# Adding the first six experts' results to batch 0's rows during the last expert

## What was changed

Batch 0's scaled rows are kept in a buffer that both stages share, and during the last expert the two results of each token are gathered and added there with their gates; a slot that belongs to the last expert reads a row of zeros instead. Stage c then gathers one row per token, the last expert's or a row of zeros, with a gate found ahead. The zero fill in stage a covers 1152 rows instead of 128. The results buffer holds one half instead of two, the late weights have five places instead of six, and stage b no longer waits for its last store; SyncE and GpSimd wait for it at the head of stage c. In stage c's prologue the first half's rows are turned and their two q products made before the second half's rows are turned.

```diff
 # stage a
-            pool.dma_start(d["ys"][TRASH:TRASH + P, :], zeros[:]).then_inc(zero_filled, 16)
+            unwritten = d["ys"][TRASH - CAP:TRASH + P, :].rearrange("(t p) c -> p t c", p=P)
+            pool.dma_start(unwritten, zeros[:].unsqueeze(1).to_broadcast([P, CAP // P + 1, C])).then_inc(zero_filled, 16)
 ...
 # stage b
-        results = sb("results", [P, TILES, C])
+        results = sb("results", [P, HTILES, C])
 ...
-        places = [... for whole in (win_raw, xs, wout_raw) for j in range(2)]
+        places = [... for whole, j in ((win_raw, 0), (win_raw, 1), (xs, 0), (wout_raw, 0), (wout_raw, 1))]
+        LATE_EXPERT = (REAL - 1) * CAP
+        TABLE_STEPS, EARLY, EARLY_SKIP = 11, 2 * TILES, 4
 ...
 # stage b, SyncE
-                    if k == 4:
+                    if k == 3:
                         sp.wait_ge(wout_split, REAL)
 ...
+            sp.dma_start(pre[:], d["x1"][0:SEQ, :].rearrange("(t p) c -> p t c", p=P)).then_inc(first_in, 16)
             body(0, False)
 ...
-            sp.wait_ge(first_in, 32)
-            sp.wait_ge(results_stored, 32 * REAL)
+            sp.wait_ge(first_in, 48)
 ...
 # stage b, GpSimd
+            pool.wait_ge(table_chain, TABLE_STEPS)
+            pool.wait_ge(bank_full, group(REAL - 2, OUT_B))
+            pool.wait_ge(results_stored, 32 * (REAL - 1))
+            for n in range(EARLY):
+                a, t = divmod(n, TILES)
+                if n >= HTILES:
+                    pool.wait_ge(early_added, n - HTILES + 1)
+                pool.indirect_dma_start(xs[:, HTILES + n % HTILES, :], None, d["ys"],
+                                        bass.IndirectOffsetOnAxis(ap=early_slots[:, a, t:t + 1], axis=0),
+                                        bounds_check=TRASH + P - 1, oob_is_err=False).then_inc(early_in[n % HTILES], 16)
 ...
 # stage b, ScalarE
+            act.wait_ge(table_chain, TABLE_STEPS)
+            for t in range(TILES):
+                last = act.activation(pre[:, t, :], pre[:, t, :], ACT.Copy, scale=first_gates[:, 2, t:t + 1])
+            last.then_inc(pre_kept, 1)
             body(REAL - 1, True)
 ...
 # stage b, VectorE
             def store_pairs(e, h, turn):
-                if not (isinstance(e, int) and e == 0):
-                    v.wait_ge(results_stored, 32 * e)
+                if not (isinstance(e, int) and e == 0 and h == 0):
+                    v.wait_ge(results_stored, 32 * e + 16 * h)
 ...
+                    if isinstance(e, int) and e == REAL - 1 and h == 0:
+                        for n in range(HTILES // 2):
+                            add_early(2 * ICH - EARLY_SKIP + HTILES // 2 * j + n)
 ...
+            def add_early(n):
+                a, t = divmod(n, TILES)
+                if n == 0:
+                    v.wait_ge(pre_kept, 1)
+                v.wait_ge(early_in[n % HTILES], 16 * (n // HTILES + 1))
+                if a:
+                    v.wait_ge(early_added, n - TILES + 1)
+                v.scalar_tensor_tensor(pre[:, t, :], xs[:, HTILES + n % HTILES, :], first_gates[:, a, t:t + 1], pre[:, t, :], ALU.mult, ALU.add).then_inc(early_added, 1)
 ...
+                        if end and ICH * h + k >= EARLY_SKIP:
+                            add_early(ICH * h + k - EARLY_SKIP)
 ...
             body(0, False)
+            find_late()
 ...
 # stage c, SyncE
+            sp.wait_ge(results_stored, 32 * REAL)
             sp.dma_start(wqT_raw, d["wqT1"].rearrange("(a p) n -> p a n", p=P)).then_inc(wqk_in, 16)
             sp.dma_start(wkT_raw, d["wkT1"].rearrange("(a p) n -> p a n", p=P)).then_inc(wqk_in, 16)
-            load_rows(0)
 ...
 # stage c, GpSimd
+            def gather_late(h):
+                for t in range(HTILES * h, HTILES * (h + 1)):
+                    rows, arrived = rows_of(0, t)
+                    pool.indirect_dma_start(rows[:, 0, :], None, d["ys"],
+                                            bass.IndirectOffsetOnAxis(ap=late_slots[:, t:t + 1], axis=0),
+                                            bounds_check=TRASH + P - 1, oob_is_err=False).then_inc(arrived, 16)
+
+            pool.wait_ge(results_stored, 32 * REAL)
+            gather_late(0)
             pool.memset(ident[:], 0.0).then_inc(consts, 1)
 ...
-            gather(0)
+            gather_late(1)
             add_bias(0)
 ...
 # stage c, ScalarE
-            for h in range(HALVES):
-                keep(0, h)
 ...
-            for t in range(TILES):
+            for t in range(HTILES):
                 norm_x2(0, t)
-            for h in range(HALVES):
-                turn_rows(h, CH * h)
+            turn_rows(0, 0)
+            for t in range(HTILES, TILES):
+                norm_x2(0, t)
             act.wait_ge(wqk_split, 6)
+            for j in range(CH):
+                act.wait_ge(v_full, v_number(0, V_AT["q", j]) + 1)
+                act.activation(q_hi[:, j, 0:HALF], ps[:, v_bank(("q", j)), :], ACT.Identity, bias=bias_u[:, j:j + 1]).then_inc(hi_done, 1)
+            turn_rows(1, 2 * CH)
 ...
 # stage c, VectorE
+            def combine_late(t):
+                place, arrived = rows_of(0, t)
+                v.wait_ge(arrived, 16)
+                v.scalar_tensor_tensor(pre[:, t, :], place[:, 0, :], late_gates[:, t:t + 1], pre[:, t, :], ALU.mult, ALU.add).then_inc(combined, 1)
+                v.wait_ge(combined, t + 1)
+                v.bn_stats(pre_stats[:, t, :], pre[:, t, :]).then_inc(pre_chain, 1)
 ...
-            v.wait_ge(consts, CONSTS)
-            add_kept(0)
 ...
-                    combine(0, t)
+                    combine_late(t)
+                if h == 1:
+                    split_rows(0, 0)
                 scale_first(h)
 ...
-            for h in range(HALVES):
-                split_rows(h, CH * h)
             v.wait_ge(wqk_split, 6)
+            for j in range(CH):
+                v.wait_ge(hi_done, CH + j + 1)
+                v.scalar_tensor_tensor(q_lo[:, j, 0:HALF], ps[:, v_bank(("q", j)), :], bias_u[:, j:j + 1], f32(q_hi[:, j, 0:HALF]), ALU.add, ALU.subtract).then_inc(v_free, 1)
+            split_rows(1, 2 * CH)
 ...
 # stage c, TensorE
-            for h in range(HALVES):
-                turn_rows(0, h, lambda c: ps[:, v_bank(("x2T", h), c), :])
+            pe.wait_ge(consts, CONSTS)
+            turn_rows(0, 0, lambda c: ps[:, v_bank(("x2T", 0), c), :])
             pe.wait_ge(wqk_split, 6)
+            pe.wait_ge(v_free, CH)
+            for p in range(CH):
+                product(pe, v_open(pe, 0, ("q", p)), [(wqk_hi[:, c, bass.ts(p, P)], wqk_lo[:, c, bass.ts(p, P)], x2T_hi[:, c, 0:HALF], x2T_lo[:, c, 0:HALF])
+                                                      for c in range(CH)]).then_inc(v_full, 1)
+            turn_rows(0, 1, lambda c: ps[:, v_bank(("x2T", 1), c), :])
             body(0, False)
```

More of the change, by code:

```diff
@@ L856, in _, with stage_b @@
             body(BATCHES + 1)
-def stage_b(nc, d, later, first_slots, first_gates, inv):
+def stage_b(nc, d, later, first_slots, first_gates, inv, pre, late, results_stored):
     EACH = 2 * ICH + HTILES // 2 + 2 * CH + HTILES // 2
@@ L885, in stage_b @@
         hT_hi, hT_lo = sb("hT_hi", [P, 2, ICH, HALF], F32R), sb("hT_lo", [P, 2, ICH, HALF], F32R)
-        results = sb("results", [P, TILES, C])
+        results = sb("results", [P, HTILES, C])
+        slot_f, early_f, late_f = (sb(n, [P, 2, TILES]) for n in ("slot_f", "early_f", "late_f"))
+        early_slots, nearest = sb("early_slots", [P, 2, TILES], U32), sb("nearest", [P, TILES])
+        late_slots, late_gates = late
         ident_done, xs_in, first_half_in, win_in, wout_in = sem("ident_done"), sem("xs_in"), sem("first_half_in"), sem("win_in"), sem("wout_in")
@@ L891, in stage_b @@
         bank_full, bank_free = sem("bank_full"), sem("bank_free")
-        later_in = [sem(f"later_in{j}") for j in range(6)]
+        later_in = [sem(f"later_in{j}") for j in range(5)]
         later_hi, later_split, first_in = sem("later_hi"), sem("later_split"), sem("first_in")
-        xsT_hi_done, hT_hi_done, results_stored = sem("xsT_hi_done"), sem("hT_hi_done"), sem("results_stored")
+        xsT_hi_done, hT_hi_done = sem("xsT_hi_done"), sem("hT_hi_done")
+        table_chain, pre_kept, early_added = sem("table_chain"), sem("pre_kept"), sem("early_added")
+        early_in = [sem(f"early_in{j}") for j in range(HTILES)]
         PIECE = 1024
@@ L903, in stage_b @@
         assert len(pieces) <= 2 * ICH
-        places = [whole[:].rearrange("p k n -> p (k n)")[:, bass.ts(j, PIECE)] for whole in (win_raw, xs, wout_raw) for j in range(2)]
+        places = [whole[:].rearrange("p k n -> p (k n)")[:, bass.ts(j, PIECE)] for whole, j in ((win_raw, 0), (win_raw, 1), (xs, 0), (wout_raw, 0), (wout_raw, 1))]
+        LATE_EXPERT = (REAL - 1) * CAP
+        TABLE_STEPS, EARLY, EARLY_SKIP = 11, 2 * TILES, 4
         def waiting(k):
@@ L950, in body @@
                     sp.dma_start(d["ys"][bass.ds(e * CAP + h * HALF, HALF), :].rearrange("(t p) c -> p t c", p=P),
```

(71 more changed lines are left out.)

## The computation

```python
x = layernorm(x + L0_attn(x))        # linear attention, 32 heads
x = layernorm(x + L0_ffn(x))         # mixture of experts, see below
x = layernorm(x + L1_attn(x))        # softmax attention within a batch
x = layernorm(x + L1_ffn(x))         # grouped routing, 8 small experts, a shared expert

# L0_ffn: 8 experts, the last one is a no-op; top 2 per token; capacity 1024 tokens per expert
h = relu(einsum('ceh,ehi->cei', inputs, experts_inter))
out = einsum('cei,eih->ceh', h, experts_out) * in_w[..., None]
combined = zeros_like(x_flat).at[used_idx].add(out.reshape(-1, hidden))
combined = combined + x_flat * (noop_w * noop_mask)[:, None]
```

## The kernel as it stood

| what | before |
| --- | --- |
| time, median of 3 runs | 2007.79 us (2006.98 to 2011.61) |
| the profiled execution's own time | 2005.36 us |
| its span in the trace | 2003.6 us |
| mean granted TensorE clock | 0.971 |
| TensorE matmul busy | 1854.1 us (93%) |
| VectorE / ScalarE / GpSimd busy | 1343.3 (67%) / 871.6 (44%) / 843.6 us (42%) |
| last matmul of stage b starts | 746.12 us |
| first transfer of stage c is issued | 750.55 us |
| gathers for batch 0 (GpSimd) | 16, from 752.71 to 773.3 us, one each 1.30 us |
| granted clock from 752 to 784 us / from 784 to 792 us | 0.50 / 0.88 |

### Profiler output for the unedited kernel

The page is one execution under the profiler, slowest core; times in us unless marked ns, Lnnn a source line. Parts: engine busy times, 40 slices in busy tenths (PEclk is TensorE's granted clock), DMA queues, the critical chain, the costliest instruction groups (busy, mean ns, idle before and its releaser), DMA issues.

```text
span 2003.6 us, 35368 instructions
## 1 busy us (share of the span) xinstructions
PE 1854.1 (93%) x11728; PEld 1620.3 (81%) x11728; DVE 1343.3 (67%) x3167; ACT 871.6 (44%) x1623; POOL 843.6 (42%) x1129
## 2 busy tenths in 40 slices
PE   7999997379999995999999999999999999999996
PEld 6888886269999984878878878878878878878885
DVE  4688887544444445786786786786786786787664
ACT  3444554233333334445445445445445445444443
POOL 4257677421111005156156156156156156155054
PEclk9999999689999996999999999999999999999998
DMA  3111221122222233012112112112112112111011
GB/s 111 64 64 63 97 72 43 54 95 89 92 89 89 71 106 114 27 49 85 38 49 86 36 51 85 35 52 84 35 53 82 36 54 81 37 53 54 11 43 64
DMA packets 80855, 129.90 MB, mean 65 GB/s; under 512 B 11184, under 2 KB 62000, under 8 KB 80720
## 3 DMA queue, kind: packets, MB, share of 16 engines
q1 hardware_dynamic: 71840, 103.91, 15.5%
q0 software_dynamic: 8880, 24.26, 4.8%
HBM read 103.48 MB, written 24.67 MB: 64 GB/s over the span
## 4 chain that ended last, share of the span: by engine, by line
PE 43%; DVE 7%; issue 5%; POOL 3%; ACT 3%; POOLq 0%; DMA 0%; DVEq 0%; ACTq 0%; SPq 0%
PE c_ps L118 10%; PE c_ps L120 9%; PE c_ps L119 9%; PE c_ps L127 3%; PE c_ps L128 3%; PE c_ps L129 3%; PE c_ps L1875 2%; PE c_ps L1936 2%; PE c_ps L1938 1%; PE c_ps L1937 1%; POOL c_pool_tmp L97 1%; ACT c_x L1477 1%; DVE c_place L1706 1%; DVE c_tmp L97 1%; PE c_ps L1841 1%
## 5 line engine op out<-in xcount | busy, mean ns | idle before, releaser
L1416 POOL TENSOR_TENSOR c_place<-c_shared_place,c_place 128x512 fp32r<-128x512 f32 x256 | 324.8, 1296 | 195.2 <-ACT c_place L1593 111.0
L1407 POOL DMA_INDIRECT c_gathered<-expert_results,c_slots x112 | 112.5, 1005 | 326.4 <-DVE c_pre L1642 299.9
L1793 DVE SCALAR_TENSOR_TENSOR c_shared_place<-c_ps,c_shared_place 128x512 f32<-128x512 f32 x256 | 170.3, 683 | 58.1 <-ACT c_shared_place L1585 58.0
L118 PE MATMUL c_ps<-c_place 128*128 128x256 f32 (+1 forms) x520 | 149.3, 287 | 16.6 <-DVE c_place L1811 9.8
L1593 ACT ACTIVATE c_place<-c_shared_place 128x512 fp32r<-128x512 f32 x128 | 80.3, 630 | 170.6 <-DVE c_shared_place L1793 169.6
L127 PE MATMUL c_ps<-c_downT_hi,c_place 128*128 128x256 f32 x512 | 149.3, 292 | 3.7 <-POOL c_place L1416 3.7
L120 PE MATMUL c_ps<-c_place 128*128 128x256 f32 (+1 forms) x520 | 147.9, 284 | 0.0
L119 PE MATMUL c_ps<-c_place 128*128 128x256 f32 (+1 forms) x520 | 147.8, 284 | 0.0
L968 POOL DMA_INDIRECT b_xs<-x_rows,expert_tokens x56 | 57.7, 1031 | 211.7 <-PE b_ps L1104 184.4
L128 PE MATMUL c_ps<-c_downT_lo,c_place 128*128 128x256 f32 x512 | 142.1, 278 | 0.0
L129 PE MATMUL c_ps<-c_downT_hi,c_place 128*128 128x256 f32 x512 | 142.0, 277 | 0.0
(11 more groups left out here) (392 smaller groups left out, 6106.6 us busy)
## 6 DMA issues: line engine op xcount, KB each, us to landing
c_x2T<-score_rows SPq DMA_DIRECT2D x64, 512.0 KB, 5.2
a_xT_raw<-xT SPq DMA_DIRECT2D x8, 1024.0 KB, 6.6
a_x_rows<-x SPq DMA_DIRECT2D x8, 1024.0 KB, 5.6
x_rows<-a_x SPq DMA_DIRECT2D x8, 1024.0 KB, 4.5
c_pre<-x_rows SPq DMA_DIRECT2D x8, 1024.0 KB
out<-c_x SPq DMA_DIRECT2D x16, 512.0 KB, 3.0
b_win_raw<-w_in SPq DMA_DIRECT2D x7, 1024.0 KB, 5.5
b_wout_raw<-w_out SPq DMA_DIRECT2D x7, 1024.0 KB, 5.8
```

Source lines behind the costliest of these rows:

```text
L118: pe.matmul(out, lh, rh, start=(j == 0), stop=False)
L1407: pool.indirect_dma_start(rows[:, a, :], None, d["ys"], bass.IndirectOffsetOnAxis(ap=slots[:, a, t:t + 1], axis=0), bounds_check=TRASH + P ...
L1416: pool.tensor_tensor(hid_lo[:, place, :], square[:, place % RING, :], f32(hid_hi[:, place, :]), ALU.subtract).then_inc(hid_split, 1)
L1793: v.scalar_tensor_tensor(square[:, place % RING, :], ps[:, s_bank(unit, k - lag), :], 0.0, factor, ALU.max, ALU.mult).then_inc(s_free, 1)
```

## Forecast, written ahead of the run

A chain of waits, not any engine's throughput, was taken to bound the handover. It gave 8 us, less 1 us for a stall and the larger zero fill: 7 us less, 2000.8 us, range 1996.5 to 2006.0.

## Timing with the edit

The kernel needs nearly the same time, 0.16% less.

| what | before | after |
| --- | --- | --- |
| median of 20 runs | 2010.10 us | 2008.26 us |
| ratio to before, with its 95% interval | 1 | 0.9984 (0.9976 to 0.9992) |
| the same in a second session, 10 runs | 1 | 0.9977 (0.9964 to 0.9990) |
| the profiled execution's own time, its span | 2005.36, 2003.6 us | 2007.99, 2006.1 us |

The changed kernel is faster by 0.16%, some 3.2 us; 7 us were forecast. Half of the executions of either kernel are about 5 us longer than the others, so the ratio counts and two single executions do not: the profiled one after the change is the longer one although the kernel is the faster one.

A forecast was written before the change was run, and what follows sets the result against it.

The forecast's parts named there:

- the handover to stage c: Between expert stage and attention stage: the chain of waits shortens, so the third q starts about 8 us earlier.
- a stall in the last expert and a larger zero fill: Last expert and zero fill: 1 us counted as added for both together.
- stage c's later batches: Stage c behind batch 0: the forecast's sum has no term for them.
- the wait of 4.35 us for the first gather: Handover: VectorE's 4.35 us wait goes, because only eight gathers remain and four are issued at once.
- the 1.5 us that VectorE was to wait for the high part of wqk: Handover: VectorE should wait some 1.5 us, an estimate, for wqk's high part, which the gather wait covered.
- The order of the prologue: Handover: the first half's two q move under VectorE's work, removing 3.9 us; four split operations give back 2.8 us.
- the hidden layer's low part: Last expert: its slack of 9.3 us takes twelve additions (5.8 us) and about 2 us of later weight loads.
- The clock came back as assumed: Handover: the third q starts about 8 us earlier if the clock comes back as before; no size of its own.

## Afterwards

### Why the prediction was wrong

The forecast was 7 us less, 2000.8 us: 8 us from the handover to stage c, less 1 us for a stall in the last expert and a larger zero fill. Measured were 0.16% and 0.23% less in two sessions, 3.2 and 4.6 us, and a median of 2008.26 us, above the range. A part of the distance to 2000.8 is the start: the forecast was counted from a median of three runs, 2007.79 us, and over 20 runs the kernel before took 2010.10.

**The main cause: a term that the sum left out.** The sum counted the handover and the last expert and put stage c's later batches at nothing, as their instructions are unaltered. That step failed. The change puts two tiles of 32 bytes a partition ahead of stages b and c. Stage c's working tiles thus lie 64 bytes further on, and TensorE's products with them take other times: those of 256 columns with the down weights 283 ns instead of 278, those with the up weights 391 instead of 396. The longer ones prevail, and the batches of stage c behind the first took 3.2 us more (1055.35 us instead of 1052.13).

The traces show it both ways: with 64 unused bytes, and nothing else, the kernel before had the durations of the changed kernel, and with the two tiles kept in an old table the changed kernel had the old ones. The times agree: the first took 1.0016 of before (interval 1.0004 to 1.0028), the second 0.9967 (0.9955 to 0.9979), 6.6 us less. The size is less certain than the cause. The second interval overlaps both of the changed kernel's (0.9976 to 0.9992 and 0.9964 to 0.9990), and over five batches at a granted clock of 1.00 the shift accounts for 1.3 us in the one kernel and 1.9 us in the other, of 2.3 us. That 6.6 us lies so close to the 7 us forecast is partly luck, as the parts of that trace add up to 6.8 - 1.1 - 0.6 = 5.1 us.

Why 64 bytes matter to TensorE's products is not shown. The Trainium skill, "SBUF — State Buffer", section "Operand start alignment", has an operand start at a multiple of its element size and says that this is about legality, not speed, its own runs having timed nothing; both places keep to the rule, and here the durations differed by these 5 ns.

**The handover: right in direction, two terms wrong.** It became shorter by 6.4 us in one trace of the changed kernel and by 5.2 in another, where 8 were forecast (to the third q product, which the forecast named, by 6.5 and 5.3). The failed step is that the wait of 4.35 us for the first gather would go "because only eight gathers remain and four of them are issued at once". The first tile did come early, 9.5 us after the last results copy instead of 14.2, but the next three additions waited another 4.1 us, and the four together 4.5 us. In a gather of the last expert's results most tokens have none and read one row of zeros, the same for all, and a packet took 0.370 us instead of 0.144. With the zero rows spread over 128 rows it took 0.136 us, the waits fell to 0.4 us and the handover by another 2.6 to 3.8 us; the time of that kernel, 0.9983, showed no gain. In its one trace the later batches took 3.5 us more, in part at a granted clock of 0.94 but also where it was 1.00; why stays open. The Trainium skill, "DMA: Bandwidth & Descriptors", section "Anatomy of one DMA — SWDGE (gpsimd) path", gives about 2.0 us and the bytes at 436 GB/s for one transfer, an estimate of 2.3 us for a gather of 128 KB. The traces show 3.3 us with the rows spread and 6.5 and 7.5 us with one row, so the measured landings are longer than that estimate.

The handover fell short by no more than 1.6 us in the first trace in part because another term missed the other way, by luck: the 1.5 us that VectorE was to wait for the high part of wqk (the product of the q and k weights) never came. ScalarE had that part ready at 767.15 us, and VectorE turned to it at 772.28 us without a wait; with the zero rows spread, when the gathers held nothing up, it did not wait for it either.

**The order of the prologue**, two q products made ahead of the second half's rows, was put at 3.9 us less 2.8 us given back. Alone, in the kernel before, it shortened the handover by 0.7 us, near the difference of 1.1. The two q products were not wholly under VectorE's work, as the forecast had it: TensorE began them at 778.61 us, at a granted clock of 0.50 until 782.6 us, and VectorE, done with its own work, waited 2.80 us for ScalarE's copies of them, which began at 783.29 us.

**The last expert.** One microsecond was counted for a stall and the zero fill. The size was right: 45.76 and 45.96 us instead of 44.82. The source was not the one named: the hidden layer's low part, whose delay was to cause the stall, was ready about 5 us before TensorE needed it, and TensorE paused once, two products starting 1.07 us apart, without waiting for an engine. Without the early gathers and additions the pause was gone and the expert took 44.82 us; which of the two causes it was not tried. The zero fill cost nothing that can be seen.

**The clock came back as assumed:** the granted clock was 1.00 from 786 to 790 us, while TensorE made the third q product, before the change and after it.

The parts of the first trace of the changed kernel add up to 6.4 - 0.9 - 3.2 = 2.3 us less, which lies within the interval of the measured 3.2 us, 1.6 to 4.8.

### What to carry to other kernels

When a change adds even a small tile, compare the durations of unaltered instructions in stages that it doesn't touch; a shift of 64 bytes made some of TensorE's products longer and others shorter here and cost nearly half of the intended gain, and a place in a table that is no longer read undid it. When absent rows are replaced by a dummy row, try a dummy of its own for each lane: here a gather's packets were slower when most of them read one row, and spreading them shortened the handover, though not the measured time of the kernel. A wait that a profile shows on the first of several transfers is not removed by having fewer of them, unless each lands as soon as before.

### What the runs showed of the hardware

Two things were not expected. By a shift of one operand by 64 bytes within the partition, TensorE's products with the down weights (256 columns, the second and third of each three) took 277 to 278 ns in three traces at the one place and 282 to 283 ns in four of five at the other, the fifth giving 284. At the second place products with w2T (512 columns) were longer too, by 1 to 4 ns, while those with the up weights (512 columns) were shorter, 390 to 393 ns instead of 395 to 398. And an indirect gather of 128 rows of 1 KB landed in 3.3 us (median) with the dummy reads spread and in 6.5 us where most reads went to one row, 0.136 against 0.370 us a packet.
